# Gated experts: four experts scaled on ScalarE, the gate taken for two blocks at once

### Which function is being tuned?

```python
def _L1_ffn_ref(x, w_shared_in, w_shared_out, w1_shared, w2, w_gate, gate_bias):
    shared_out = _swiglu(fx @ w_shared_in) @ w_shared_out      # silu(a) * b of two halves
    logits = fx @ w_gate + gate_bias                           # 8 experts
    probs = jax.nn.softmax(logits, axis=-1)
    top_val, top_idx = jax.lax.top_k(probs, 2)
    wdense = jnp.zeros((S, 8)).at[jnp.arange(S)[:, None], top_idx].add(top_val)
    hid = _swiglu(fx @ w1_shared)
    for e in range(8):
        routed_out = routed_out + wdense[:, e:e + 1] * (hid @ w2[e])
    return shared_out + routed_out
...
x = x + _L1_ffn_ref(_layernorm(x), ...)
```

### Which lines change?

In both gated expert stages ScalarE now scales the products of experts 0 to 3: sixteen activations of 128x128 a block, from PSUM into SBUF, with the token's weight as their scale. VectorE accumulates experts 4 to 7 as before and adds the four scaled products in three additions for each half of the block. ScalarE also copies the logits out of PSUM and writes x back. The gate's steps run once for two blocks, on 64 elements instead of 32, in the second unit of a pair; TensorE forms logits two blocks ahead, and its order in a unit is new. In the last stage the means and variances, which nothing reads there, are left out. PSUM banks are split by engine: parts 0 and 2 of a block are freed by ScalarE (`by_act`), parts 1 and 3 by VectorE (`r_used`).

```diff
# TensorE
                 if k == 0:
                     pe.wait_ge(hid_done, n * 2 + 2)
-                if k >= 2:
-                    pe.wait_ge(r_used, n * 4 + k - 1)
-                elif later(n):
-                    pe.wait_ge(r_used, n * 4 + k - 1)
+                if k >= 2 or later(n):
+                    pe.wait_ge(r_used if k % 2 else by_act, n * 2 + k // 2)
...
             def unit(n, u):
+                transpose_x(n + 2)
                 shared(n, u)
+                logits(n + 2, u)
                 routed(n, u, 0)
-                logits(n + 1, 1 - u)
+                hidden(n + 1, 1 - u, 0)
                 routed(n, u, 1)
-                hidden(n + 1, 1 - u, 0)
                 routed(n, u, 2)
-                transpose_x(n + 2)
                 hidden(n + 1, 1 - u, 1)
                 routed(n, u, 3)
# ScalarE
-            def exp(n):
-                act.wait_ge(exp_in, n + 1)
+            def exp(pair):
+                act.wait_ge(exp_in, pair + 1)
+                if later(pair):
+                    act.wait_ge(weighed, pair)
                 nc.scalar.activation(prob[:, :, :], logit[:, :, :], ACT.Exp).then_inc(exp_out, 1)
...
+            def copy_logit(pair, u):
+                act.wait_ge(logit_ps, pair * 2 + u + 1)
...
+                nc.scalar.activation(logit[:, u * BT:(u + 1) * BT, :], ps_logit, ACT.Copy).then_inc(logit_sb, 1)
+
+            def scale(n, u, half, pair):
+                if half == 0 and u == 0:
+                    act.wait_ge(weighed, pair + 1)
+                act.wait_ge(r_ps, n * 4 + 2 * half + 1)
+                if later(n):
+                    act.wait_ge(folded, n * 2 + half - 1)
+                for t in range(2):
+                    for e in range(HALF):
+                        at = u * BT + half * 2 + t
+                        ins = nc.scalar.activation(scaled[:, half, t, e, :], ps_r[:, t, e * D:(e + 1) * D], ACT.Copy,
+                                                   scale=weight[:, at, e:e + 1])
+                ins.then_inc(by_act, 1)
+
+            def copy_x(n):
+                act.wait_ge(folded, n * 2 + 2)
+                nc.scalar.activation(c["x"][:, bass.ds(n * BT, BT), :], fresh[:, :, :], ACT.Copy).then_inc(added, 1)
...
+            def pair_of_units(pair):
+                n = pair * 2
+                copy_xt(n + 2, 0)
+                if later(pair):
+                    copy_x(n - 1)
+                copy_logit(pair + 1, 0)
+                scale(n, 0, 0, pair)
+                silu(n + 1, 0)
+                scale(n, 0, 1, pair)
+                silu(n + 1, 1)
+                copy_xt(n + 3, 1)
+                copy_x(n)
+                copy_logit(pair + 1, 1)
+                exp(pair + 1)
+                scale(n + 1, 1, 0, pair)
+                silu(n + 2, 0)
+                scale(n + 1, 1, 1, pair)
+                silu(n + 2, 1)
# VectorE
+            def add_scaled(n, half, step, settle):
+                here = fresh[:, half * 2:half * 2 + 2, :]
+                dve.wait_ge(by_act, n * 2 + half + 1)
+                step(nc.vector.tensor_tensor(sums[:, :, :, :], scaled[:, half, :, 0:2, :], scaled[:, half, :, 2:4, :], ALU.add))
+                settle()
+                step(nc.vector.tensor_tensor(sums[:, :, 0, :], sums[:, :, 0, :], sums[:, :, 1, :], ALU.add))
+                settle()
+                dve.wait_ge(r_used, n * 2 + half + 1)
+                nc.vector.tensor_tensor(here, here, sums[:, :, 0, :], ALU.add).then_inc(folded, 1)
+                dve.wait_ge(folded, n * 2 + half + 1)
...
+            def unit(n, u, pair):
...
+                add_shared(n)
+                if u:
+                    gate_front(pair + 1, g_step, g_settle)
                 multiply(n + 1, 1 - u, 0)
+                add_routed(n, u, 0, step, settle, (lambda i: gate_back(pair + 1, i, g_step, g_settle)) if u else None)
+                add_scaled(n, 0, step, settle)
                 multiply(n + 1, 1 - u, 1)
+                add_routed(n, u, 1, step, settle, (lambda i: gate_back(pair + 1, 8 + i, g_step, g_settle) if i < 7 else None) if u else None)
+                add_scaled(n, 1, step, settle)
+                if u:
+                    gate_back(pair + 1, 15, g_step, g_settle)
+                if out_dram is None:
+                    measure(n, step, settle)
...
```

More of the change, by code:

```diff
@@ L959, in gated_expert_stage @@
         gbias, order = sb("gbias", [P, BT, NE]), sb("order", [P, BT, NE])
+        TWO = 2 * BT
         xh, xt = sb("xh", [P, BT, D]), sb("xt", [P, 2, BTOK])
@@ L962, in gated_expert_stage @@
         hid = sb("hid", [P, 2, 2, BTOK])
[L963 to L966, removed]
+        logit, prob, left, cand, pick1, pick2 = (
+            sb(n, [P, TWO, NE]) for n in ("logit", "prob", "left", "cand", "pick1", "pick2"))
+        weight = sb("weight", [P, TWO, NE])
+        peak, total = sb("peak", [P, TWO]), sb("total", [P, TWO])
+        fresh, stats, fresh_moments = sb("fresh", [P, BT, D]), sb("stats", [P, BT, 6]), sb("fresh_moments", [P, BT, 2])
+        scaled, sums = sb("scaled", [P, 2, 2, HALF, D]), sb("sums", [P, 2, HALF // 2, D])
         ps_xt, ps_ab, ps_r, ps_so = c["psum"][:, 0], c["psum"][:, 1:3], c["psum"][:, 3:7], c["psum"][:, 7]
         ps_logit = ps_xt[:, 0:BT * NE].rearrange("p (t e) -> p t e", e=NE)
-        weights, stored, rstd_done, centred, dve_chain, gate_chain = (
-            sem(n) for n in ("weights", "stored", "rstd_done", "centred", "dve_chain", "gate_chain"))
+        weights, stored, rstd_done, centred, dve_chain, gate_chain, summed, added, measured, by_act, folded, passed = (
+            sem(n) for n in ("weights", "stored", "rstd_done", "centred", "dve_chain", "gate_chain", "summed", "added", "measured",
+                             "by_act", "folded", "passed"))
         xh_done, xt_ps, xt_sb, logit_ps, logit_sb, exp_in, exp_out, ab_ps, gate_sb, hid_done, so_ps, r_ps, r_used, weighed = (
@@ L975, in gated_expert_stage @@
         n_weights = 16 * 6
-        GATE = 16
+        GATE = 17
         take_roots, take_rstd = rstd_steps(c, tag, double=False)
@@ L1043, in _ @@
             transpose_x(1)
+            logits(1, 1)
             hidden(0, 0, 1)
             def unit(n, u):
+                transpose_x(n + 2)
                 shared(n, u)
+                logits(n + 2, u)
                 routed(n, u, 0)
-                logits(n + 1, 1 - u)
+                hidden(n + 1, 1 - u, 0)
                 routed(n, u, 1)
-                hidden(n + 1, 1 - u, 0)
                 routed(n, u, 2)
-                transpose_x(n + 2)
                 hidden(n + 1, 1 - u, 1)
@@ L1096, in _ @@
-            copy_xt(0, 0)
-            ahead(0, 0)
-            each_pair(act, blocks, lambda n, u: ahead(n + 1, 1 - u))
+            def copy_logit(pair, u):
+                act.wait_ge(logit_ps, pair * 2 + u + 1)
+                if later(pair):
+                    act.wait_ge(exp_out, pair)
+                nc.scalar.activation(logit[:, u * BT:(u + 1) * BT, :], ps_logit, ACT.Copy).then_inc(logit_sb, 1)
[11 more added lines that the diff above has]
+                ins.then_inc(by_act, 1)
@@ new lines, in copy_x @@
+            def copy_x(n):
+                act.wait_ge(folded, n * 2 + 2)
+                nc.scalar.activation(c["x"][:, bass.ds(n * BT, BT), :], fresh[:, :, :], ACT.Copy).then_inc(added, 1)
+            copy_xt(0, 0)
+            copy_logit(0, 0)
+            silu(0, 0)
+            copy_xt(1, 1)
+            copy_logit(0, 1)
+            silu(0, 1)
+            exp(0)
+            def pair_of_units(pair):
+                n = pair * 2
+                copy_xt(n + 2, 0)
+                if later(pair):
+                    copy_x(n - 1)
[12 more added lines that the diff above has]
+                silu(n + 2, 1)
@@ L1100, in _ @@
+            pair_of_units(0)
+            with act.Fori(1, blocks // 2) as pair:
+                pair_of_units(pair)
+            copy_x(blocks - 1)
         @block.vector
@@ L1103, in _ @@
             dve.sem_inc(rstd_done, 1)
-            wide = lambda t: t.rearrange("p (a o) -> p a o", o=1).broadcast_to([P, BT, NE])
+            wide = lambda one: one[:, :].rearrange("p (a o) -> p a o", o=1).broadcast_to([P, TWO, NE])
+            every = lambda row: row[:, 0:1, :].broadcast_to([P, TWO, NE])
             def multiply(n, u, k):
@@ L1120, in gate_back, with gate_front @@
-            def gate_back(n, u, i, g_step, g_settle):
-                if i == 0:
-                    dve.wait_ge(exp_out, n + 1)
-                    g_step(nc.vector.tensor_reduce(total[:, :], prob[:, :, :], AX.X, ALU.add))
+            def gate_front(pair, step, settle):
+                dve.wait_ge(logit_sb, pair * 2 + 2)
+                step(nc.vector.tensor_tensor(logit[:, :, :], logit[:, :, :], every(gbias), ALU.add))
+                settle()
+                step(nc.vector.tensor_reduce(peak[:, :], logit[:, :, :], AX.X, ALU.max))
+                settle()
```

(108 more changed lines are left out.)

7 lines of the change are left out of this document (removed).

### What did one profiled run look like?

The page is one execution under the profiler, slowest core; times in us unless marked ns, Lnnn a source line. Parts: engine busy times, 40 slices in busy tenths (PEclk is TensorE's granted clock), DMA queues, the critical chain, the costliest instruction groups (busy, mean ns, idle before and its releaser), DMA issues. The chain is left out here.

```text
span 4223.7 us, 109527 instructions
## 1 busy us (share of the span) xinstructions
PE 3851.0 (91%) x33888; PEld 2817.7 (67%) x33904; DVE 2877.3 (68%) x10735; ACT 2410.2 (57%) x6593; POOL 1294.6 (31%) x1697
## 2 busy tenths in 40 slices
PE   4999997989987999999999988889999999999887
PEld 3666665767765788888888864457777676776543
DVE  6999997668865555555555549966556555656698
ACT  4999997422233555555555542246666666666422
POOL 2222222333333333333333331123333333333211
PEclk9999998989998999999999999999999999999999
DMA  5444443000000122222222210000000000000000
GB/s 107 41 40 38 38 40 37 0 8 0 0 3 13 24 23 24 23 23 23 23 23 23 23 24 0 0 22 1 0 1 0 1 0 1 0 1 1 14 18 17
DMA packets 137031, 74.00 MB, mean 18 GB/s; under 512 B 10896, under 2 KB 135216, under 8 KB 136368
## 3 DMA queue, kind: packets, MB, share of 16 engines
q1 hardware_dynamic: 136880, 72.44, 13.9%
HBM read 14.74 MB, written 4.19 MB: 4 GB/s over the span
## 5 line engine op out<-in xcount | busy, mean ns | idle before, releaser
L681 POOL TENSOR_SCALAR c_prob<-c_prob,c_share 128x128 f32<-128x128 f32 (+1 forms) x1024 | 423.9, 425 | 763.3 <-DVE c_share L798 763.2
L1942 ACT ACTIVATE r_prob<-banks,r_nmax 128x256 f32<-128x256 f32 x1028 | 407.0, 477 | 406.0 <-DVE r_nmax L2028 351.4
L2028 DVE TENSOR_REDUCE r_nmax<-banks 128x2 f32<-128x512 f32 x514 | 331.0, 685 | 415.0 <-PE banks L2157 415.0
L2149 PE MATMUL banks<-r_kt,r_spread 128*128 128x256 f32 x2064 | 491.3, 381 | 14.4 <-DMA r_stack<-r_parts 14.4
L724 ACT ACTIVATE c_prob<-c_sc,c_nmax 128x128 f32<-128x128 f32 (+1 forms) x1028 | 456.3, 446 | 47.1 <-DVE c_nmax L788 46.1
L379 ACT ACTIVATE a_prob<-a_sc,a_nmax 128x256 f32<-128x256 f32 x1026 | 450.8, 505 | 45.7 <-DVE a_nmax L451 42.1
L451 DVE CUSTOM_DVE_ANT_0 a_sc<-banks,a_bias 128x256 f32<-128x256 f32 x1028 | 387.8, 417 | 66.9 <-PE banks L551 54.8
L788 DVE CUSTOM_DVE_ANT_0 c_sc<-banks,c_mask 128x128 f32<-128x128 f32 (+1 forms) x1028 | 323.6, 352 | 139.7 <-PE banks L883 67.6
L2149 PEld LDWEIGHTS banks<-r_kt,r_spread 128*128 128x128 f32 x2064 | 374.3, 191 | 55.6 <-issue 15.1
L561 PE MATMUL banks<-ident,a_prob 128*128 128x128 f32 x2048 | 315.0, 277 | 28.1 <-ACT a_pt L388 18.1
L1154 DVE SCALAR_TENSOR_TENSOR g_fresh<-banks,g_weight,g_fresh 128x128 f32<-128x128 f32 x1024 | 311.6, 341 | 4.8 <-PE banks L1035 0.9
(11 more groups left out here) (287 smaller groups left out, 8215.4 us busy)
## 6 DMA issues: line engine op xcount, KB each, us to landing
a_stack<-a_parts SPq DMA_DIRECT2D x408, 64.0 KB
r_stack<-r_parts SPq DMA_DIRECT2D x408, 64.0 KB
x_stream<-in_x SPq DMA_DIRECT2D x8, 512.0 KB, 7.3
a_bias<-in_a_bias SPq DMA_DIRECT2D x4, 1024.0 KB, 8.6
out<-x_stream SPq DMA_DIRECT2D x16, 256.0 KB, 2.3
g_w<-in_g_w SPq DMA_DIRECT2D x2, 512.0 KB
f_w<-in_f_w SPq DMA_DIRECT2D x4, 128.0 KB
g_w_in<-in_g_in SPq DMA_DIRECT2D x2, 256.0 KB
```

The source lines that it names most:

```text
L681: ins = nc.gpsimd.tensor_scalar(prob[:, at, span], prob[:, at, span], 0.0, share[:, at, t:t + 1], ALU.add, ALU.mult)
L1942: ins = nc.scalar.activation(prob[:, s % 4, i, :], ps_s[:, s % 4, i * SEQ:(i + 1) * SEQ], ACT.Exp, bias=nmax[:, s % 4, i:i + 1], scale=-1.0)
L2028: nc.vector.tensor_reduce(nmax[:, s % 4, :], ps_s[:, s % 4].rearrange("p (i k) -> p i k", i=2), AX.X, ALU.min).then_inc(m_done, 1)
L2149: nc.tensor.matmul(ps_s[:, s % 4, i * SEQ:(i + 1) * SEQ], spread[:, u, q0:q0 + UQ].rearrange("p q h t -> p (q h t)"), kt[:, u, :], start=i ...
```

### What were the times without the change?

| what | value |
|---|---|
| median of three runs | 4223.6 us |
| profiled execution: its own time, its span | 4225.55 us, 4223.7 us |
| granted TensorE clock, mean | 0.978 of full speed |
| busy over the whole span: PE, DVE, ACT, POOL | 91%, 68%, 57%, 31% |
| first and last start of the accumulation, L1154 | 2523.0 us and 4218.6 us, 1024 instructions in the two stages |
| time in L1154 | 311.6 us, 341 ns each |
| matmul records of L1035 (routed), 128x512 | 605 ns each |
| table loads of ACT in 60 us of the last stage (L1084, L1088) | 7, 1283 ns each |
| what PE waited for from 3990 to 4200 us | 18.3 us for L1154, 18.2 us for the product of the hidden halves, L1110 |

### Faster or slower?

Change in run time: +0.36%.

The changed kernel takes 4238.2 us (median of six runs, 4237.2 to 4244.5) against 4224.6 us for the kernel before on the same chip: 1.0036 times as long, with a 95% interval of 1.0026 to 1.0047. It is 13.6 us slower, where 57 us less had been forecast. The profiled execution took 4244.5 us, a span of 4242.2 us; it is the longest of the six, so that the two traces differ by 18.5 us where the medians differ by 13.6.

The account below looks back on a forecast made before the run. VectorE, busy 92.32 of 100 us, bounded the kernel before; afterwards no engine is full and TensorE's 13.0 us a block is the floor. Pair savings, 2.2 x 16 + 1.35 x 16 = 57 us, gave 4168 us, range 4138 to 4200.

Parts of the forecast that it names:

- 12.5 us of work a block in the first stage and 10.8 in the last: VectorE's predicted need per block after the change, less than TensorE's 13.0 us; before, a block took 15.7 us.
- 4.3, 1.3 and 0.4 us taken away: VectorE, per block: 16 of 32 accumulations (4.3 us), half the gate's steps (about 1.3), the write of x (0.4) leave it.
- 1.7 in the last stage: VectorE, last stage: the dropped statistics save a further 1.7 us.
- two folds of 1.4 added: VectorE, per block: the change adds two folds of about 1.4 us.
- a serial order that eats part of the gain: Second unit of each pair: fold through gate, scalings, table load and silu to accumulation run serially; the full 86 us not expected.
- about 27 us in the last stage and 28.7 in the first: Time for a pair of blocks, following the serial order: 13.5 and 14.35 us a block.
- The eight scalings: ScalarE, in the second unit's serial order after the exponential: taken at 0.2 to 0.25 us each.
- the way to a slower kernel: ScalarE waits in order for exponential, write and weights: 5 us more a pair, 80 us, about 4247 us; slower's chance 0.08.
- The starts and ends of the stages: Both gated expert stages: time at their starts and ends was taken as about even with the kernel before.
- Table loads: ScalarE, second unit of a pair: a table load of 1.28 us stands in the serial order between eight scalings and silu.

### Why was the prediction wrong?

The prediction was a gain of 57 us, to 4168 us, in a range of 4138 to 4200; measured were 4238.2 us, 13.6 us slower than before.

The main cause of the measured outcome is a serial chain between VectorE and ScalarE, longer than it had been reckoned: a pair of blocks takes 32.27 us in the first stage and 31.38 in the last, where the kernel before takes 31.47 and 31.50 and 28.7 and 27 had been forecast. In the odd unit of each pair (the second of its two blocks) the front of the gate, three short steps, stands behind the last fold of the block before and the shared addition; a fold is the three additions by which VectorE gathers the products that ScalarE scaled. Behind the front ScalarE takes the exponential, eight scalings in 2.16 us, a table load of 1.28 us and the silu, while VectorE idles 4.30 us and TensorE up to 2.8. When the front alone was moved ahead of that fold, with VectorE writing x in both kernels, the time went from 4243.3 to 4186.0 us with the same instructions. That is 0.990 times the kernel before, and inside the range that had been forecast, but by a kernel that had not been forecast.

That the change ended slower, and not a little faster, also hangs on a term that the forecast put at nothing: VectorE's additions and comparisons within SBUF are held up while GpSimd normalises, 1.64 us a pair. With GpSimd's two instructions cut from 512 to 16 elements the pair lost just that, and the kernel took 4216.0 us, 8.7 us less than the kernel before on that chip.

Point by point:

- VectorE bounds the kernel before, and the change leaves it 12.5 us of work a block in the first stage and 10.8 in the last. The figures were near: 12.6 and 11.2 us were measured, against 14.6 and 14.5 before. But the terms that were given for them (4.3, 1.3 and 0.4 us taken away, 1.7 in the last stage, two folds of 1.4 added) make 11.3 and 9.6 us of the 14.5 before; that the folds take 1.6 us and GpSimd's hold 0.8 us a block would fill most of the gap.
- The two units of a pair hold a serial order that eats part of the gain. Right, and even its links were named.
- "Followed through a pair, that gives about 27 us in the last stage and 28.7 in the first." This is the step that failed: 31.38 and 32.27 us were measured. The links were right and their sizes short, and one term was missing. The missing one is the largest: GpSimd holds VectorE up by 1.64 us a pair. The eight scalings had been taken at 0.2 to 0.25 us each, 1.6 to 2.0 us, from activations without a pointer to a scale; they take 2.16 us from the first start to the last end, some 0.35 us more, twice a pair. A fold, taken at 1.4 us, is 1.6 us, four times a pair. Steps of the gate on 64 elements space the accumulations by 0.39 us, where those on 32 elements in the kernel before space them by 0.36, some sixteen times. By this estimate it is some 3.7 us together, against 3.6 that are missing in the first stage; of these, only GpSimd's part was shown by a run. In the last stage 4.4 us are missing. There VectorE also waited for ScalarE's copy of x, 0.97 and 0.85 us a pair, but with VectorE writing x itself the pair fell by only 0.25 us, so that part of the last stage stays open.
- In a chain without slack every such term counts in full and sixteen times. A sum of this sort deserved a wider range: the way to a slower kernel, every engine idling in turn, had been priced at 5 us more a pair, 4247 us, and given a chance of 0.08; 4.4 and 3.6 us more a pair is what happened.
- The starts and ends of the stages were called about even. They are not, though by less than the one trace of the change says. There the starts take 5.3 and 3.6 us more and the ends 3.2 and 1.6 us. But some 2.7 us of each start are a clock that rose late in this execution: in two other kernels with the same start it rose 8 to 9 us after the first transposition instead of 16, and the starts took 23.7 to 23.8 us instead of 26.5, against 21.2 and 22.9 before. What is left may be the second gate and the second set of logits ahead of the first block; no run shows it. Forming those logits later changed neither the time (4238.3 us) nor these starts (24.2 and 24.0 us).
- Table loads: that the one before the silu lies on the path was right (without the exponential the first stage's pair is 1.43 us shorter). The load before the exponential does not: it runs while ScalarE waits for VectorE, whose result comes 1.34 us after the load's end in the first stage and 0.44 us in the last.
- Not the cause: TensorE's clock. It was granted 0.97 of its full rate instead of 1.00 in the steady part, in short spells after TensorE had idled 1.9 to 2.8 us, but in the first stage pairs with and without one take the same 32.27 us, and so do those of the last stage with 31.38.
- Not the cause: the copy of x in ScalarE's queue. Put back on VectorE the time was 4243.3 us, since the weights of the next pair, formed after the same fold and now also after that write, held the same scalings.

On ScalarE's price the Trainium skill would have helped. "ScalarE: Activation LUTs", section "What ACT_TABLE_LOAD costs", gives 186 ns plus 0.833 ns an element for an activation, about 93 ns more for a pointer operand, and an overlap of about 93 ns between two in a row; an estimate by it for 128 elements with a pointer is 386 ns, one every 0.29 us. The trace agrees on the first, with a mean of 384 ns, but not on the second: they start every 0.25 us. The measured 2.16 us for eight lie between the forecast's 1.6 to 2.0 us and the estimate's 2.4.

### What carries over to other kernels?

Work that is moved to another engine because the first is full pays only if the two don't then wait for each other in turn: write the order of both queues side by side, and look for a result that one produces last and the other needs first. Here a cheap producer (three steps of the gate) placed one fold earlier was worth 57 us, four times what the whole change had lost. Work that moves from PSUM accumulations to additions within SBUF has a new neighbour in GpSimd, and its hold belongs in the sum. Where a wait is taken away and nothing comes of it, look for the second wait that ended at the same time, and for what the edit itself put ahead of it. Before a longer start is blamed on the order of the work, compare when the clock rose. And a chain without slack is priced from rows of the same operand forms, with the neighbours' contention, or the range is made wide.

### What did the runs show of the hardware?

- VectorE's additions and comparisons with both inputs in SBUF were held up beside GpSimd's normalising: 0.21 us became 1.02 us and 0.68 us became 1.29 us beside a GpSimd instruction of 1.04 us, while the accumulation with one input in PSUM kept its 0.34 us. With GpSimd's two instructions cut to 16 elements, 0.22 to 0.27 us each, they took 0.21 and 0.68 us again. The Trainium skill, "SBUF — State Buffer", section "SBUF: two separate sides", says that the two engines share a pair of ports as an exclusive lock for the whole instruction, for a VectorE operation with two SBUF inputs too; the trace agrees. The folds that replaced PSUM accumulations came under this lock, and so did the gate's comparisons: 1.64 us a pair together.
- ScalarE loads a function table before it waits for the input of the activation that needs it. In the change's first stage the load ahead of the exponential stood at 2606.36 to 2607.64 us and the exponential, after 1.34 us of waiting for VectorE, at 2608.98: that load cost nothing. The load ahead of the silu, right behind the scalings, cost its whole 1.28 us, and without both loads the pair was 1.43 us shorter.
- TensorE's granted clock fell to 1.2 GHz after idle times of 2.78 us in every second pair of the change's first stage, where every pair has that idle time: four matmuls took up to 3.67 us instead of 1.98. Without the exponential the same idle time of 2.77 us stood in each pair of that stage from the second on, and the four took 1.98 us each time. It was mostly back at 2.4 GHz for the next group. Such a spell cost nothing in the change and 0.9 us a pair without the exponential, in the last stage, where the chain around it had become shorter; a spell that covered two groups cost 0.8 to 0.9 us in the first stage, too.
- At the start of a stage, after 8 us and more in which TensorE idled, the clock rose to 2.4 GHz 8.1 to 8.9 us after the first transposition in six traces of stages and 15.7 to 16.2 us after it in four, with the same order of work at the start. The first shared addition came 18.0 and 20.8 to 20.9 us after it, a difference of 2.8 us a start; in two of the kernels one stage had the early rise and the other the late one.
